# A cross-attention kernel: the product U by four 32-row tiles of full width instead of sixteen 32x32 tiles, and the block transposes moved to the end of the preceding step

**Profiler page.** One profiled execution on the slowest core, in us unless ns is written; L12 is line 12 of the kernel. 1 busy time (PEld: TensorE's weight loads), 2 busy tenths in 40 slices (PEclk: granted clock), 3 DMA queues, 4 the chain that ended last, 5 costly groups with the idle time before them and its releaser, 6 DMA issues.

```text
span 689.1 us, 22249 instructions
## 1 busy us (share of the span) xinstructions
PE 657.8 (95%) x9020; PEld 454.1 (66%) x9020; DVE 436.5 (63%) x656; ACT 408.8 (59%) x782; POOL 311.9 (45%) x275
## 2 busy tenths in 40 slices
PE   8989999999899998999999998999989999999877
PEld 8655666676576666666566666667657666666556
DVE  3376676666567666567657667567666766757761
ACT  5665666656556565656656665566656655665441
POOL 1326436363543635445453633636454363544441
PEclk9999999999999999999999999999999999999999
DMA  5301202011020110102011020201102011010000
GB/s 148 86 5 29 59 16 60 26 36 40 11 67 17 49 35 26 45 16 67 18 37 48 3 65 18 57 27 36 40 11 67 17 47 37 9 33 17 17 25 25
DMA packets 55531, 25.69 MB, mean 37 GB/s; under 512 B 28752, under 2 KB 55120, under 8 KB 55440
## 3 DMA queue, kind: packets, MB, share of 16 engines
q1 hardware_dynamic: 54864, 23.74, 13.1%
q10 hardware_dynamic: 576, 0.53, 0.3%
HBM read 19.66 MB, written 4.19 MB: 35 GB/s over the span
## 4 chain that ended last, share of the span: by engine, by line
PE 90%; issue 4%; DVE 3%; ACT 1%; DMA 1%; DVEq 0%; SPq 0%
PE ps_s L773 17%; PE ps_r L833 12%; PE ps_r L826 11%; PE ps_r L667 10%; PE ps_r L668 8%; PE ps_r L669 8%; PE ps_o L667 6%; PE ps_o L668 6%; PE ps_o L669 6%; PE ps_r L674 1%; PE ps_r L885 1%; DVE ct_lo L559 1%; PE ps_r L680 1%; DMA c_in<-in_ctx 1%; DVE p_t L610 1%
## 5 line engine op out<-in xcount | busy, mean ns | idle before, releaser
L406 POOL TENSOR_TENSOR p_sb<-p_sb,rowinv 128x1024 f32<-128x1024 f32 x64 | 121.7, 1902 | 231.6 <-DVE rowinv L632 231.6
L446 ACT ACTIVATE g_sb<-ps_r 128x512 f32<-128x512 f32 x240 | 142.7, 596 | 77.0 <-PE ps_r L669 72.4
L454 ACT ACTIVATE u_sb<-ps_r 128x384 fp32r<-128x384 f32 x256 | 104.9, 495 | 126.7 <-PE ps_r L833 126.7
L417 POOL TENSOR_TENSOR u_sb<-u_all,u_sb 128x384 fp32r<-128x384 f32 x128 | 126.8, 1010 | 89.2 <-ACT u_all L462 89.2
L618 DVE TENSOR_TENSOR u_sb<-ps_r,u_sb 128x384 fp32r<-128x384 f32 x128 | 65.4, 553 | 145.5 <-ACT u_sb L454 145.5
L833 PE MATMUL ps_r<-p_t,c_u 32*32 32x128 f32 x3072 | 154.0, 274 | 0.0
L826 PE MATMUL ps_r<-p_t,c_u 32*32 32x384 f32 x3072 | 133.0, 495 | 12.6 <-DVE p_t L610 10.1
L773 PE MATMUL ps_s<-g_sb,h_t 128*64 128x512 f32 x512 | 124.0, 605 | 0.4 <-ACT h_t L439 0.4
L833 PEld LDWEIGHTS ps_r<-p_t,c_u 32*32 32x32 f32 x3072 | 97.1, 103 | 39.9 <-issue 39.1
L667 PE MATMUL ps_o<-u_sb,b_hi 128*128 128x256 f32 (+1 forms) x396 | 115.1, 291 | 7.7 <-issue 7.7
L668 PE MATMUL ps_o<-u_sb,b_hi 128*128 128x256 f32 (+1 forms) x396 | 111.3, 281 | 0.0
(11 more groups left out here) (77 smaller groups left out, 692.3 us busy)
## 6 DMA issues: line engine op xcount, KB each, us to landing
c_u<-in_ctx SPq DMA_DIRECT2D x128, 48.0 KB, 1.9
x_in<-in_x SPq DMA_DIRECT2D x16, 256.0 KB, 2.8
x_res<-in_x SPq DMA_DIRECT2D x32, 128.0 KB, 2.2
out_x<-x_res SPq DMA_DIRECT2D x32, 128.0 KB, 1.9
c_in<-in_ctx SPq DMA_DIRECT2D x16, 192.0 KB, 3.1
g_sb<-in_L_xattn_Wq ACTq DMA_DIRECT2D x1, 512.0 KB, 5.3
g_sb<-in_L_xattn_Wo SPq DMA_DIRECT2D x1, 512.0 KB, 10.2
g_sb<-in_L_xattn_Wk SPq DMA_DIRECT2D x1, 384.0 KB, 4.9
```

Of the source, the lines that this page charges most:

```text
L406: nc.gpsimd.tensor_tensor(probs[:, :, :], probs[:, :, :], rowinv[:, :].unsqueeze(2).to_broadcast([P128, HEADS, NK]), ALU.mult).then_inc(p_ ...
L417: nc.gpsimd.tensor_tensor(u_chunk(u_lo, p, c), u_all[n][:, :].rearrange("p (h q) -> p h q", q=BLK), u_chunk(u_hi, p, c).bitcast(F32), ALU. ...
L446: nc.scalar.activation(g_sb[(p // GP + 1) % 2][:, HSTEP * (p % GP) + i, :], g_bank(i, step_like(it, p)), ACT.Copy).then_inc(g_out, 1)
L454: nc.scalar.activation(u_chunk(u_hi, p, c), u_bank(c), ACT.Copy).then_inc(u_hi_done, 1)
```

**Old kernel.**

| what | value |
|---|---|
| time, median of 3 | 693.46 us (692.53 to 695.96) |
| the profiled execution: its time / its span | 690.95 us / 689.1 us |
| busy: PE, PEld, DVE, ACT, POOL | 657.8 (95%), 454.1 (66%), 436.5 (63%), 408.8 (59%), 311.9 (45%) us |
| granted TensorE clock | 0.997 |
| chain that ended last | PE 90%, issue 4%, DVE 3%, ACT 1%, DMA 1% |
| of it U (L826 and L833) | 23% |
| exponential, L498 ACT | x64, mean 1058 ns |
| copy of U for GpSimd, L462 ACT | two in 0.91 us (start 311.40) |
| low parts on GpSimd, L417 POOL | x128, mean 1010 ns |
| starts of the first low part of U on VectorE | 299.75, 310.43, 320.13, 330.07 us |

**Reference program.**

```python
h = _layernorm(x, gamma, beta)
Q = (h @ Wq).reshape(B, NQ, N_HEADS, HEAD_DIM)
K = (context @ Wk).reshape(B, NC, N_HEADS, HEAD_DIM)
V = (context @ Wv).reshape(B, NC, N_HEADS, HEAD_DIM)
attn = jnp.einsum('bihd,bjhd->bhij', Q, K)
attn = jax.nn.softmax(attn, axis=-1) * scale
vals = jnp.einsum('bhij,bjhd->bihd', attn, V).reshape(B, NQ, INNER)
out = vals @ Wo + bo
return x + out
```

**Patch.** U's weights are now all 96 context columns of a 32-row block, so one matmul makes 96 x 512 (16 heads of 32 tokens); the tiles and copies of U have 96 partitions and 512 elements. Rows 96 to 127 are filled by three DMAs a step from the fourth head of each quad. The block transposes of the probabilities stand in the preceding step, behind the low parts of U, and wait for that step's probabilities; the residual add stands behind the subtraction.

```diff
-        u_sb = [sb(f"u_sb{i}", [P128, 2, MAINS, DTOK], F32R) for i in range(2)]
-        u_all = [sb(f"u_all{i}", [P128, QUARTER]) for i in range(2)]
+        u_sb = [sb(f"u_sb{i}", [P128, 2, HEADS, DTOK], F32R) for i in range(2)]
+        u_all = [sb(f"u_all{i}", [DC, BANK]) for i in range(2)]
...
         def u_bank(c):
-            return ps_r[:, U_BANK[c], 0:QUARTER].rearrange("p (h q) -> p h q", q=BLK)
+            return ps_r[0:DC, U_BANK[c], :].rearrange("p (h q) -> p h q", q=BLK)
...
+            def move_thirds(p):
+
+                t = (p - 3) % 2
+                v = u_sb[(p - 3) // 2 % 2][:, :, :, t * P128:(t + 1) * P128].bitcast(F32)
+                v = v.rearrange("p a (q j) t -> p (a q) j t", j=4)
+                for j in range(3):
+                    sp.dma_start(v[DC:P128, :, j, :],
+                                 v[THIRD * j:THIRD * (j + 1), :, 3, :]).then_inc(u_moved[t], 16)
...
             def step(it, p):
...
+                if has_u(like - 1):
+
+                    wait(sp, u_lo_pool, it, p, lambda P: u_count(P, CHUNKS - DVE_CHUNKS))
+                    move_thirds(p)
...
             def probs_blocks(it, p):
 
-                if has_u(step_like(it, p)):
-                    wait(dve, p_done, it, p, lambda P: P - 1)
+                if has_u(step_like(it, p) + 1):
+                    wait(dve, p_done, it, p, lambda P: P)
                     for c in range(CHUNKS):
-                        wait(dve, u_done[c], it, p, lambda P: 4 * u_count(P, 1))
+                        wait(dve, u_done[c], it, p, lambda P: u_count(P + 1, 1))
                     nc.vector.transpose(p_t[:, :, :, :].rearrange("p b h q -> p h b q"),
-                                        p_sb[p % 2][:, :, :].rearrange("p h (b k) -> p h b k", k=BLK)
+                                        p_sb[(p - 1) % 2][:, :, :].rearrange("p h (b k) -> p h b k", k=BLK)
                                         ).then_inc(pt_done, 1)
...
             def step(it, p):
                 like = step_like(it, p)
-                probs_blocks(it, p)
...
                 for c in range(DVE_CHUNKS):
                     u_low(it, p, c)
+                probs_blocks(it, p)
...
-                if has_rows(like):
-                    residual(it, p)
                 if like < PAIRS:
...
                                             ALU.subtract).then_inc(sub_done, 1)
+                if has_rows(like):
+                    residual(it, p)
...
-                def main(c, b):
-                    rows = slice(BLK * c, BLK * c + BLK)
-                    for j in range(3):
-                        third = slice(THIRD * j, THIRD * j + THIRD)
-                        last = nc.tensor.matmul(ps_r[third, U_BANK[c], 0:QUARTER], c_u[g][rows, t, b, third],
-                                                quads_of(rows, b)[:, :, 0:3, :], start=(b == 0), stop=(b == 1))
+                for b in range(2):
+                    for c in range(CHUNKS):
+                        rows = slice(BLK * c, BLK * c + BLK)
+                        last = nc.tensor.matmul(ps_r[0:DC, U_BANK[c], :], c_u[g][rows, t, b, :],
+                                                p_t[rows, b, :, :], start=(b == 0), stop=(b == 1))
                         if b == 1:
                             last.then_inc(u_done[c], 1)
 
-                def rider(c, j, b):
-                    rows = slice(BLK * c, BLK * c + BLK)
-                    last = nc.tensor.matmul(rider_third(c, j), c_u[g][rows, t, b, THIRD * j:THIRD * j + THIRD],
-                                            quads_of(rows, b)[:, :, 3, :], start=(b == 0), stop=(b == 1))
-                    if (j, b) == (2, 1):
-                        last.then_inc(u_done[c], 1)
...
-                    wait(pe, u_lo_dve, it, p, lambda P: u_count(2 * ((P - 5) // 2) + 4, DVE_CHUNKS))
-                    wait(pe, u_lo_pool, it, p, lambda P: u_count(2 * ((P - 5) // 2) + 4, CHUNKS - DVE_CHUNKS))
+                    for t in range(2):
+                        wait(pe, u_moved[t], it, p, lambda P: 16 * 3 * ((P - 5) // 2 + 1))
...
             def last_pair(t):
 
-                pe.wait_ge(u_lo_dve, DVE_CHUNKS * (PAIRS - 1 + t))
-                pe.wait_ge(u_lo_pool, (CHUNKS - DVE_CHUNKS) * (PAIRS - 1 + t))
+                pe.wait_ge(u_moved[t], 16 * 3 * (PAIRS // 2))
```

More of the change, by code:

```diff
@@ L62 @@
 HSTEP = HEADS // GP
-MAINS = 12
 BLK = 32
@@ L66 @@
 THIRD = DC // 3
-QUARTER = MAINS * BLK
 CHUNKS = 4
@@ L193, in xattn_kernel @@
         u_hi, u_lo = ([u[:, part, :, :] for u in u_sb] for part in range(2))
-        b_fourth = [u[1][0:DC, 8:12, P128:2 * P128] for u in (u_hi, u_lo)]
+        b_fourth = [u[1][0:DC, 3:HEADS:4, P128:2 * P128] for u in (u_hi, u_lo)]
         ct_first = [u[0][0:DC, 0:2, :].rearrange("p h t -> p (h t)") for u in (u_hi, u_lo)]
@@ L208, in xattn_kernel @@
         u_begun = sem("u_begun")
+        u_moved = [sem(f"u_moved{i}") for i in range(2)]
         c_u_in = [sem(f"c_u_in{i}") for i in range(2)]
@@ L295, in u_chunk @@
             tok = p % 2 * P128 + c * BLK
-            return u[(p - 2) // 2 % 2][:, :, tok:tok + BLK]
+            return u[(p - 2) // 2 % 2][0:DC, :, tok:tok + BLK]
         def u_bank(c):
-            return ps_r[:, U_BANK[c], 0:QUARTER].rearrange("p (h q) -> p h q", q=BLK)
[L301 to L307, removed]
+            return ps_r[0:DC, U_BANK[c], :].rearrange("p (h q) -> p h q", q=BLK)
         block = stack.enter_context(nc.Block())
@@ L357, in step @@
                     for c in range(CHUNKS):
-                        wait(sp, u_done[c], it, p, lambda P: 4 * u_count(P, 1))
+                        wait(sp, u_done[c], it, p, lambda P: u_count(P, 1))
                     load_u_keys(group, (p // GP + 1) % 2)
@@ L452, in u_from_bank @@
                 if has_u(step_like(it, p)):
-                    wait(act, u_done[c], it, p, lambda P: 4 * u_count(P + 1, 1))
+                    wait(act, u_done[c], it, p, lambda P: u_count(P + 1, 1))
                     nc.scalar.activation(u_chunk(u_hi, p, c), u_bank(c), ACT.Copy).then_inc(u_hi_done, 1)
@@ L461, in u_whole @@
                     wait(act, u_lo_pool, it, p, lambda P: u_count(P, CHUNKS - DVE_CHUNKS) + n - 1)
-                    nc.scalar.activation(u_all[n][:, :], ps_r[:, U_BANK[c], 0:QUARTER], ACT.Copy).then_inc(u_all_done, 1)
+                    nc.scalar.activation(u_all[n][:, :], ps_r[0:DC, U_BANK[c], :], ACT.Copy).then_inc(u_all_done, 1)
             for b in range(2):
@@ L848, in quad_product @@
                     last = split_product(ps_o[:, tok], b_hi[:, q, j, :], b_lo[:, q, j, :],
-                                         u_hi[buf][:, 3 * q + j, tok], u_lo[buf][:, 3 * q + j, tok],
+                                         u_hi[buf][:, 4 * q + j, tok], u_lo[buf][:, 4 * q + j, tok],
                                          start=(q == 0 and j == 0), stop=(q == QUADS - 1 and j == 2))
```

**Forecast.** TensorE, busy 95% of the span, was taken as the bound; U's shortening was worth 38 us, but a longer loop would leave 0.3 to 0.5 us per four steps, 5 to 8 in all: 687 us, between 671 and 701.

**After the run.** Change in run time: -3.7%.

The kernel after takes 666.15 us (median of 4, 665.03 to 671.4), the one before 693.0 us (690.52 to 695.96): a ratio of 0.963, 95% interval 0.956 to 0.969. The profiled execution has a span of 664.0 us against 689.1. The time predicted was 687 us with a range from 671 to 701, so the direction was right and the size was not.

What follows compares the result with a forecast made beforehand.

Steps and rivals of the forecast that it cites:

- the loop through VectorE: From U's start through VectorE and ScalarE to the next U: about 9.4 to 9.5 us with the handovers, longer than TensorE's 9.1.
- the step with keys: Fourth step of four: TensorE waits for the keys' low part behind a subtraction ending 0.7 us later; 10.7 grows to about 11.2.
- the 2.5 us that it puts down to the tail: The third's DMA: off the path in the middle, costing about 2.5 us at the tail.
- U's four rounds: U on TensorE: four rounds like the scores' (1.94 us), about 1.9 instead of 2.50 us, 0.6 less in each of 64 steps.
- Three steps of four: The steps that lasted 9.7 to 9.9 us before: each gains 0.25 to 0.4 us.
- The strongest way to the other side: VectorE's later subtraction holds up TensorE 0.2 us more every step, through GpSimd's low parts or transfers: 700 us; slower: 0.20.

**Why the prediction was wrong in its size.**

The main cause of the outcome is the new form of U. On TensorE, which is busy for 95% of the time, U takes 1.90 us a step instead of 2.50; with that form alone, and transposes and residual where they were, the kernel takes 656.34 us against 693.65 of the kernel before in the same runs. About 31 of these 37 us are the shorter U, and about 6 are stalls of TensorE in the kernel before that the one with the new form doesn't have. The moves alone do nothing (693.06 us). On top of the new form the moved transposes cost 15.4 us: with only them put back the kernel takes 650.78 us, and with them moved 666.15.

The prediction had 0.3 to 0.5 us of gain in a cycle of four steps; 2.26 were measured over thirteen cycles. Three terms make up nearly all of the difference: the loop through VectorE was put too long, by about 0.6 us in a cycle; so was the step with keys, by 0.4; and the kernel before was slower than it had been read, by about 0.7. The sum had slips of its own: its terms (0.25 to 0.4 for each of three steps, less 0.5) give 0.25 to 0.7 us, and the 2.5 us that it puts down to the tail are not in the 687, which would have been 688 to 691 with them.

- *TensorE bounds the kernel, and U's four rounds, like the scores' four rounds, take about 1.9 us.* Right: 1.90 us by the timeline.
- *The moved transposes stand between U's low parts and the row maximum, and a second loop, through VectorE and ScalarE back to the next U, becomes longer than TensorE's own work.* Right as a mechanism, and its size is the first step that failed. It was put at 9.4 to 9.5 us from the start of U to the next; the timeline shows 9.21 (and 9.18 from one low part to the next). The sum had added the durations of the rows and then handovers on top. But VectorE's rows overlap: two low parts of 0.68 us each took 1.20 from the first start to the transpose's, and the transpose of 1.23 took 1.16 to the maximum's. ScalarE's eviction too started 0.1 us before the exponential's end. The overlaps pay for the handovers. With the transposes put back a plain step is 9.11 us, TensorE's own time, so the loop costs 0.07 us there instead of 0.3 to 0.4.
- *The step with keys grows from 10.7 to about 11.2 us.* It measured 10.8 to 10.9. The subtraction ended 7.45 us after U's start, 0.4 later than before and not 0.7, from the same overlaps; and the keys' low part moved by 0.12 us only, from 7.25 to 7.37, since before it had waited for the keys' high part, which the prediction left out. Still this step is where the moved transposes cost most: 10.1 us with them put back, 0.7 less, which is 9.4 of the 15.4 us over thirteen such steps.
- *Three steps of four lasted 9.7 to 9.9 us before.* This is the second step that failed, a reading. One of them lasted 10.09 us, where U waited 0.33 us for the transposes, which stood behind the residual and the statistics; after, it lasts 9.18. And every second step with keys lasted 11.7 to 12.1 us and not 10.7, in five passes of the eight-step loop, since TensorE stood, probably for want of instructions: 5.8 us in all. With the new form the queue that loads instructions moved 13 packets instead of 83. In every run with 13 or 22 packets the stall is gone; in every one with 83 or 94 it is there, and it made a step up to 4.1 us longer, the lower clock behind it included. The prediction looked at one stretch of 22 us and took its steps for all 64.
- *The strongest way to the other side, 0.2 us more in every step.* It did not happen. GpSimd's low parts grew from 1.01 to 1.29 us and the DMAs moved 24 MB more, and neither is waited for in the middle.
- *The DMAs that fill rows 96 to 127 of U, a third of each fourth head at a time, cost about 2.5 us at the tail.* TensorE waited 2.0 us for them there, 0.3 with the transposes put back. The whole tail lost 4.7 us. In the last steps, which make no G, U waits for the residual now behind the subtraction, 4.8 us in two waits, and one of them, of 2.33 us, was followed by a U of 3.48 us instead of 1.97; further on TensorE waits 3.70 us for U's low parts on VectorE (2.05 with the transposes put back). The granted clock was 0.50 from 608 to 610 us, 0.83 over the whole stretch from 605 to 615 us, and 0.54 in the last 9 us (0.98 before), so TensorE was at its 1.2 GHz level for part of it. The Trainium skill, "TensorE: Matmul & The Clock Gate", part 1 on the clock gate, has the clock drop to half after TensorE idles and rise with sustained work; by that rule, the trace agrees. With the transposes put back the waits for U are at most 1.6 us and no U is slow, though the last products run at the lower level there as well (granted clock 0.62 from 630 to 640 us and 0.50 behind), where the clock fell while TensorE was at work, after waits of 2.05 and 1.10 us.

Timeline of the kernel after on TensorE, 605 to 613 us, at the tail:

```profile
605.60 0.28 PE L673 MATMUL ps_o<-u_sb,b_lo 128*128 128x256 f32 x1
608.21 3.48 PE L829 MATMUL ps_r<-p_t,c_u 32*96 32x512 f32 x16 [2.33 <-DVE x_res L605]
611.62 1.94 PE L777 MATMUL ps_s<-g_sb,h_t 128*64 128x512 f32 x8
```

And the row of the window from 605 to 615 us (us; busy time and count of PE, PEld, DVE, ACT, POOL; granted clock; DMA share; GB/s):

```profile
605.00:615.00 10.00, 7.67 (x44) 3.77 (x43) 7.00 (x10) 4.08 (x7) 4.00 (x4) 0.83 0.23 54
```

What stays open is why the old form needed 2.50 us. By the rate of the scores (512 columns in about 0.43 us) each of its sixteen tiles had only 1.3 us to stream. The shortness of the rider matmuls is unlikely as the cause: the new form cut into 128-column matmuls took 1.93 us, though on tiles of 96 columns and not of 32. It was not that mains and riders stood in blocks: in turn they took 2.76. It was not the semaphore increments: with 4 instead of 16 U took 2.42. The number of records (matmuls and weight loads counted alike) fits best: 192 in 2.50 us is 13.0 ns each, 256 in the new form's cut into 64 columns took 11.2 ns each, and 128 fit into the 1.9 us of streaming. But the same 192 records in another order took 2.76 us, so the count is not the whole of it, and no run separates it from what tiles of 32 columns side by side cost each other.

**What to carry to other kernels.**

Where one engine is near 100%, shorten its own work first, and price every operation that the same change puts between two waits of a loop: here the form was worth 37 us, and the transposes moved with it took back 15.4, while the residual's new place earned 5.6. Size a loop by starts to starts from the timeline, not by a sum of durations plus handovers, and take step lengths over a whole pass of the program's loop before calling one of them typical. Count records when tiling a matmul into small pieces: 128 in 1.9 us were free here, 256 of the same form and 192 of the old one were not, though the count alone isn't shown to be the cause.

**What the runs showed of the hardware.**

- Cutting 32x96 matmuls of 512 columns into 128-column ones, each with a weight load of 0.16 us, cost 0.03 us in 1.90; cutting them into 64-column ones cost 0.97 us.
- The Trainium skill, "TensorE: Matmul & The Clock Gate", section "The cost: per-tile semaphore tail", has increments on tiled matmuls queue up, at about 26 ns each. Here twelve fewer shortened U by 0.08 us, 7 ns each; the measurement decides for this kernel, where most of the twelve came while other tiles were still at work.
- A loop of eight steps stalled TensorE once a pass where the kernel has 18,040 or more records of matmuls and weight loads (83 and 94 packets on the instruction queue), and not with 13,944 or 7,800 (22 and 13 packets). The step was 1.0 to 1.5 us longer in the kernel before, and up to 4.1 us where the granted clock fell to 0.50 behind the stall. That it is the loading of instructions is not shown.
